# Row maxima written into the score stack by eight-byte DMAs, with head stacks that pass through DRAM

## The diff under test

Tokens are no longer taken in blocks of 128 but with a step: pass c of `max_scores` takes the queries 4q + c (q = 0..127) as its stationary operand, an access with a step of four float16 elements. Partition q then holds the maxima of the four queries 4q to 4q+3, which lie side by side in the row of `qs`; each part of the maxima goes there by one DMA of 128 pieces of eight bytes. `max_rows` on TensorE and `row_stack` on VectorE are gone, and `scores` waits for the DMA. The stacks are filled by six DMAs per group of four heads, out of a DRAM copy of the query and key parts that two DMAs per group write. The high part of the maxima is made by the same form of instruction as the low part.

```diff
-                nrow = sb(p1, "nrow", [P, 2, T, 2], F16)
-                ident16 = sb(p1, "ident16", [P, P], F16)
+                nrow = sb(p1, "nrow", [P, 2, 2, T], F16)
+                zero4 = sb(p1, "zero4", [P, T])
+                qs_v = qs[:].rearrange("p r (q t) -> p r t q", t=T)
...
                 def ring_max(h, c):
-                    return c if h == 0 else 5 * h - 1 + (c if c < 2 else c + 1)
+                    return T * h + c
...
+                        def store_parts(m, qk):
+                            sp.wait_ge(split_done, place[("QK", m, qk)] + 1)
+                            sp.dma_start(qk_d[m, qk], qk_hl[:, qk]).then_inc(qk_out[qk], 16)
+
                         def stacks(m):
-                            sp.wait_ge(split_done, place[("QK", m, 1)] + 1)
-                            for i in range(GH):
-                                h = GH * m + i
-                                r = h % RING
-                                wait(sp, st_full, 2 * (h - RING + 1))
-                                for tile, qk, parts in ((qs, 0, (0, 1, 0)), (ks, 1, (0, 0, 1))):
-                                    for j, part in enumerate(parts):
-                                        sp.dma_start(tile[HD * j:HD * j + HD, r, :],
-                                                     qk_hl[HD * i:HD * i + HD, qk, part, :]).then_inc(stack_in[r], 16)
+                            for qk in range(2):
+                                sp.wait_ge(qk_out[qk], 16 * (m + 1))
+                            wait(sp, st_full, 2 * GH * (m - 1))
+                            r0 = GH * m % RING
+                            for tile, qk, parts in ((qs, 0, (0, 1, 0)), (ks, 1, (0, 0, 1))):
+                                for j, part in enumerate(parts):
+                                    sp.dma_start(tile[HD * j:HD * j + HD, r0:r0 + GH, :],
+                                                 qk_d[m, qk].rearrange("(i d) l n -> d i l n", i=GH)[:, :, part, :]).then_inc(stack_in[m % 2], 16)
+
+                        def rows(h):
+                            sp.wait_ge(row_done, h + 1)
+                            wait(sp, st_full, 2 * (h - RING + 1))
+                            for part in range(2):
+                                sp.dma_start(qs[3 * HD + part:3 * HD + part + 1, h % RING, :], nrow[:, h % 2, part, :]).then_inc(row_in[h % 2], 16)
...
+                            if i == 1:
+                                store_parts(m + 2, 0)
+                            rows(s + 2)
+                            if i == 2:
+                                store_parts(m + 2, 1)
+                            if i == 3:
                                 stacks(m + 2)
...
-                            pe.matmul(ring_ps[:, ring_max(h, c) % 2, :], qs[0:3 * HD, h % RING, P * c:P * c + P],
+                            pe.matmul(ring_ps[:, ring_max(h, c) % 2, :], qs_v[0:3 * HD, h % RING, c, :],
                                       ks[0:3 * HD, h % RING, :], start=True, stop=True).then_inc(ring_full, 1)
-
-                        def max_rows(h):
-                            pe.wait_ge(row_done, h + 1)
-                            wait(pe, ring_free, ring_row(h) - 1)
-                            rows = ring_ps[:, ring_row(h) % 2, :].bitcast(F16)
-                            for c in range(T):
-                                mm = pe.transpose(rows[0:2, P * c:P * c + P], nrow[:, h % 2, c, :], ident16[:])
-                            mm.then_inc(ring_full, 1)
...
                             if c == 0:
-                                pe.wait_ge(ring_free, ring_row(h) + 1)
+                                pe.wait_ge(row_in[h % 2], 32 * (h // 2 + 1))
...
-                            dve.tensor_scalar(nrow[:, h % 2, :, 0], nmax[:, h % 2, :], 1.0 / ONES_ROW, None,
-                                              ALU.mult).then_inc(row_hi, 1)
+                            wait(dve, row_in[h % 2], 32 * (h // 2))
+                            dve.scalar_tensor_tensor(out=nrow[:, h % 2, 0, :], in0=nmax[:, h % 2, :], scalar=1.0 / ONES_ROW,
+                                                     in1=zero4[:], op0=ALU.mult, op1=ALU.add).then_inc(row_hi, 1)
...
-                        def row_stack(h):
-                            dve.wait_ge(ring_full, ring_row(h) + 1)
-                            rows = ring_ps[:, ring_row(h) % 2, :].bitcast(F16)
-                            dve.tensor_copy(qs[3 * HD:3 * HD + 2, h % RING, :], rows[0:2, 0:S]).then_inc(ring_free, 1)
...
-                                if m:
-                                    for h in range(GH * (m - 1), GH * m):
-                                        pool.wait_ge(stack_in[h % RING], 96 * (h // RING + 1))
+                                wait(pool, qk_out[qk], 16 * m)
```

More of the change, by code:

```diff
@@ L138, in hybrid_layer @@
     ctx_d = nc.dram_tensor("ctx_scratch", (B * G, T, P, P), F32).ap()
+    qk_d = nc.dram_tensor("qk_scratch", (B * G, 2, P, 2, S), F16).ap()
     x1_d = nc.dram_tensor("x1_scratch", (B * T, P, H), F32).ap()
@@ L303, in hybrid_layer @@
                 x0_in = [sem(f"x0_in{t}") for t in range(FIRST)]
-                stack_in = [sem(f"stack_in{r}") for r in range(RING)]
+                stack_in = [sem(f"stack_in{i}") for i in range(2)]
+                qk_out = [sem(f"qk_out{i}") for i in range(2)]
+                row_in = [sem(f"row_in{i}") for i in range(2)]
                 ctx_out = [sem(f"ctx_out{i}") for i in range(2)]
@@ L321, in ring_max @@
                 def ring_max(h, c):
-                    return c if h == 0 else 5 * h - 1 + (c if c < 2 else c + 1)
-                def ring_row(h):
-                    return 5 * h + 6 if h < TOT - 1 else 5 * TOT - 1
+                    return T * h + c
                 def turn_group(n):
@@ L390, in load_x @@
                             sp.dma_start(xt[:, n % 2], x_t[n // T, n % T]).then_inc(xt_in, 16)
-                        def stacks(m):
-                            sp.wait_ge(split_done, place[("QK", m, 1)] + 1)
-                            for i in range(GH):
-                                h = GH * m + i
-                                r = h % RING
-                                wait(sp, st_full, 2 * (h - RING + 1))
-                                for tile, qk, parts in ((qs, 0, (0, 1, 0)), (ks, 1, (0, 0, 1))):
-                                    for j, part in enumerate(parts):
-                                        sp.dma_start(tile[HD * j:HD * j + HD, r, :],
-                                                     qk_hl[HD * i:HD * i + HD, qk, part, :]).then_inc(stack_in[r], 16)
+                        def store_parts(m, qk):
+                            if m >= GROUPS:
+                                return
+                            sp.wait_ge(split_done, place[("QK", m, qk)] + 1)
+                            sp.dma_start(qk_d[m, qk], qk_hl[:, qk]).then_inc(qk_out[qk], 16)
+                        def stacks(m):
+                            if m >= GROUPS:
+                                return
+                            for qk in range(2):
[7 more added lines that the diff above has]
+                        def rows(h):
+                            if not live(h):
+                                return
+                            sp.wait_ge(row_done, h + 1)
+                            wait(sp, st_full, 2 * (h - RING + 1))
+                            for part in range(2):
+                                sp.dma_start(qs[3 * HD + part:3 * HD + part + 1, h % RING, :], nrow[:, h % 2, part, :]).then_inc(row_in[h % 2], 16)
                         def context(m):
@@ L408, in _ @@
                             sp.dma_start(x_first(t), x_t[t // T, t % T]).then_inc(x0_in[t], 16)
-                        stacks(0)
-                        stacks(1)
+                        for m in range(2):
+                            for qk in range(2):
+                                store_parts(m, qk)
+                            stacks(m)
                         for s in SLOTS:
@@ L416, in _ @@
                                 load_x(load_at[s])
-                            if i == 3 and m + 2 < GROUPS:
+                            if i == 1:
+                                store_parts(m + 2, 0)
+                            rows(s + 2)
+                            if i == 2:
+                                store_parts(m + 2, 1)
+                            if i == 3:
                                 stacks(m + 2)
-                            if i == 3 and m >= 1:
-                                context(m - 1)
+                                if m >= 1:
+                                    context(m - 1)
                         for i in range(2):
@@ L428, in max_scores @@
                                 return
-                            if c == 0:
-                                pe.wait_ge(stack_in[h % RING], 96 * (h // RING + 1))
+                            if c == 0 and h % GH == 0:
```

(34 more changed lines are left out.)

## The computation

```python
x = x + attn_a(layernorm(x), qkvw, qkvb, ow, ob)
...
def attn_a(x, ...):                       # HEADS = 32, hd = 32, B = 8, S = 512
    qkv = (x @ attn_qkvw + attn_qkvb).reshape(B, S, 3, HEADS, hd)
    scores = einsum('bhqd,bhkd->bhqk', q, k) * scale
    probs = softmax(scores, axis=-1)
    ctx = einsum('bhqk,bhkd->bhqd', probs, v)
```

## The kernel as it stood

| what | value |
|---|---|
| time, median of 3 runs | 3538.57 us (3536.8 to 3539.32) |
| the profiled execution: time, span | 3538.65 us, 3536.9 us |
| TensorE matmul (PE) busy | 3315.7 us, 94% |
| weight load (PEld), overlaps PE | 1731.0 us, 49% |
| VectorE (DVE) busy | 2195.5 us, 62% |
| ScalarE (ACT) busy | 1794.7 us, 51% |
| GpSimd (POOL) busy | 1852.7 us, 52% |

### One profiled run, no edit

The page is one execution under the profiler, slowest core; times in us unless marked ns, Lnnn a source line. Parts: engine busy times, 40 slices in busy tenths (PEclk is TensorE's granted clock), DMA queues, the critical chain, the costliest instruction groups (busy, mean ns, idle before and its releaser), DMA issues. The chain is left out here.

```text
span 3536.9 us, 65428 instructions
## 1 busy us (share of the span) xinstructions
PE 3315.7 (94%) x25288; PEld 1731.0 (49%) x25288; DVE 2195.5 (62%) x4099; ACT 1794.7 (51%) x2126; POOL 1852.7 (52%) x2065
## 2 busy tenths in 40 slices
PE   0899999999999999999999489999899999999999
PEld 0345555554555455555554245555455555554443
DVE  8377777777777777777777657776355555542311
ACT  3267767777767777777667421221244555552000
POOL 2266667666766767676666312222365555541422
PEclk9999999999999999999999689999999999999999
DMA  4011111111111111111111435553322222313533
GB/s 178 24 40 49 44 49 44 50 44 50 44 50 44 53 47 45 49 43 43 37 39 40 154 108 167 167 167 132 108 78 96 102 96 98 106 72 124 197 143 137
DMA packets 198225, 297.02 MB, mean 84 GB/s; under 512 B 33276, under 2 KB 147964, under 8 KB 196894
## 3 DMA queue, kind: packets, MB, share of 16 engines
q1 hardware_dynamic: 193246, 276.05, 24.0%
q10 hardware_dynamic: 4608, 16.78, 1.2%
q0 software_dynamic: 64, 0.01, 0.0%
HBM read 141.71 MB, written 100.67 MB: 69 GB/s over the span
## 5 line engine op out<-in xcount | busy, mean ns | idle before, releaser
L696 POOL TENSOR_TENSOR elo<-e,ehi 128x1024 f16<-128x1024 f32 x256 | 607.9, 2375 | 530.3 <-ACT ehi L558 530.3
L608 DVE TENSOR_REDUCE nmax<-ring_ps 128x1 f32<-128x512 f32 x1024 | 686.6, 688 | 313.8 <-PE ring_ps L432 287.9
L491 PE MATMUL proj_ps<-xnT,wqk 128*128 128x512 f16 x3072 | 749.1, 380 | 3.3 <-DVE xnT L659 2.5
L552 ACT ACTIVATE e<-st_ps,exp_scale 128x1024 f32<-128x1024 f32 x512 | 570.5, 1114 | 350.4 <-PE st_ps L452 293.4
L558 ACT ACTIVATE ehi<-st_ps,exp_scale 128x1024 f16<-128x1024 f32 x512 | 569.8, 1113 | 125.4 <-PE ctx_ps L472 123.1
L491 PEld LDWEIGHTS proj_ps<-xnT,wqk 128*128 128x128 f16 x3072 | 299.1, 97 | 373.6 <-issue 6.6
L1442 PE MATMUL f_ps<-wT,fxT 128*128 128x512 f16 x1920 | 435.5, 381 | 3.0 <-DMA fxT<-xT_scratch 3.0
L469 PE MATMUL ctx_ps<-v_sb,ehi 128*128 128x65 f16 x4096 | 375.3, 193 | 24.2 <-DVE sums L641 14.8
L452 PE MATMUL st_ps<-qs,ks 98*128 98x512 f16 x1024 | 392.0, 383 | 2.4 <-ACT ehi L558 2.3
L432 PE MATMUL ring_ps<-ks,qs 96*128 96x512 f16 x1024 | 389.0, 380 | 1.8 <-DVE nmax L608 1.5
L469 PEld LDWEIGHTS ctx_ps<-v_sb,ehi 128*128 128x128 f16 x4096 | 299.1, 98 | 181.8 <-DVE sums L641 72.2
(11 more groups left out here) (235 smaller groups left out, 4756.9 us busy)
## 6 DMA issues: line engine op xcount, KB each, us to landing
fxT<-xT_scratch SPq DMA_DIRECT2D x64, 512.0 KB, 3.5
qs<-qk_hl SPq DMA_DIRECT2D x768, 32.0 KB, 1.9
ks<-qk_hl SPq DMA_DIRECT2D x768, 32.0 KB, 1.9
ctx_scratch<-ctx SPq DMA_DIRECT2D x64, 256.0 KB, 2.5
ct<-ctx_scratch SPq DMA_DIRECT2D x32, 512.0 KB, 4.7
xb<-in_L_attn_a_x_dram SPq DMA_DIRECT2D x32, 512.0 KB, 4.4
x_scratch<-xb SPq DMA_DIRECT2D x32, 512.0 KB, 2.6
xT_scratch<-xT SPq DMA_DIRECT2D x32, 512.0 KB, 3.1
```

Source lines behind the costliest of these rows:

```text
L491: mm = pe.matmul(proj_ps[:], wqk[:, wp, c, H * qk + P * g:H * qk + P * g + P], xnT[:, b % 2, xp, c, :], start=(n == 0), stop=(n == 23))
L552: nc.scalar.activation(e32[:, half], st_ps[:, half], ACT.Exp, scale=exp_scale[:, 0:1]).then_inc(e32_done, 1)
L608: dve.tensor_reduce(nmax[:, h % 2, c:c + 1], ring_ps[:, ring_max(h, c) % 2, :], AX.X, ALU.max, negate=True).then_inc(ring_free, 1)
L696: nc.gpsimd.tensor_tensor(elo[:, h % 2, 2:4, :], e32[:, 1], ehi[:, h % 2, 2:4, :], ALU.subtract).then_inc(elo_pool, 1)
```

## Timing with the edit

The kernel now needs 2.9% less time.

The changed kernel takes 3433.20 us (3432.53 to 3434.76, 4 runs) against 3537.69 us (3536.63 to 3539.32) for the kernel before in the same comparison: 104.5 us less, a ratio of 0.9705 with a 95% interval of 0.969 to 0.972. The forecast was 3440 us.

The account below looks back on a forecast made before the run. The prediction took TensorE to set the pace in the slot loop, busy 891.5 of 900 us. Its sum was 3538.6 - 108 + 5 + 5, so about 3440 us, with a range of 3415 to 3490 us.

Parts of the forecast that it names:

- The price of what leaves: TensorE's slot loop: the four transposes of each head open a gap of 0.42 us, 108 us over 256 heads.
- VectorE's copy: Slot loop: VectorE's copy of the row goes too, but VectorE has slack; no saving was counted.
- The rows land in time: Two added DMAs a head, needed about 6.7 us later, are in time even at twice a stack DMA's 1.9 us.
- The stacks' detour is hidden: The stacks' way through DRAM is asked for more than a slot ahead, so it costs no time.
- the last heads: About 5 us less saving where the projections have run out and TensorE no longer sets the pace.
- new waits: Another 5 us less saving for waits that come up once the slot is shorter.
- The load with a step of four: Stepped weight load of the maxima's 1024 matmuls, expected to cost little or nothing; a packed load lasts 98 ns.
- the way to the other side: Stepped load several times slower, TensorE waiting some 0.15 us each: 154 us against 108 saved, near 3585 us; chance of slower 0.10.

## Looking back

### Why the prediction was right

The main cause of the 104.5 us is that TensorE, which is busy 99% of the attention's slot loop (a slot is one head's turn), no longer runs four transposes of two columns for each of 256 heads. With the transposes put back into the changed kernel, together with the waits they stand behind, it went from 3433.2 to 3538.8 us: 105.6 us, or 0.414 us a head.

**The price of what leaves.** The prediction read 0.42 us a head from the distance between the starts of the work around the transposes, 108 us in all. 105.6 us were measured. The transposes' own record in that slot says 0.38 us; the distance between neighbours says what they cost. It was read at one place: in 182 heads whose transposes follow six projection matmuls they open 0.41 us, and in 72 heads without projections there 0.49 us.

**VectorE's copy.** The prediction took the end of VectorE's copy of each row as worth nothing, since VectorE has slack, although it is worth the same 107 us in busy time. A dearer copy put back (175 us of work) cost 7.3 us, so the copy itself was worth an estimated 4 to 5 us at most, and the change gave most of its busy time back: the instruction that makes the high part of the maxima went from a median of 173 ns to 536 ns, and VectorE's busy time over the whole span fell by 24 us only. The instruction's new form is not the reason, since with the transposes put back the same instruction took 164 ns; the last section says with what the long ones coincide.

**The rows land in time.** The prediction allowed a head's maxima, now written into the query stack as rows by two DMAs, twice the 1.9 us of a stack DMA, out of a slot of 6.7 us. They land 2.5 us after the first is issued (2.0 us each), TensorE waits for them once in the loop, for 0.2 us, and 4.1 us are left at the median. With a further leg through DRAM, which kept SyncE, the engine that issues the DMAs, waiting for 3.3 us a head, the kernel took 3518.9 us.

**The stacks' detour is hidden.** The prediction held that the stacks, the copies of the query and key parts that the score matmuls read, may pass through DRAM because they are asked for early. It is so, and there is more to it. The detour shortens SyncE's work from 24 issues for each four heads to eight. With the 24 direct DMAs put back into the changed kernel it took 3959.8 us: 24 issues of about 0.6 us stood between one head's rows and the next, so that both rows and stacks came late, and TensorE's mean granted clock fell to 0.90 in the loop. The same 24 issues, half of them placed ahead of the wait for a row, took 3519.8 us. The prediction counted when DMAs leave and when they land, and not the time of the engine that issues them. That this did no harm is luck as far as the prediction goes: the change had taken care of it.

**The terms that were off.** The prediction took 5 us off for the last heads and 5 us for new waits. Of the first at most 2.4 us appear (105.6 of the 108 us), of the second nothing: TensorE's waits between 130 and 1800 us are 16.3 us where they were 17.2 us. In their place stand two terms that the sum did not have. The load with a step of four, "little or nothing" in the prediction, costs 5 to 7 us (113 against 96 ns a load; packed, the kernel takes 3427.8 us), or 5 to 7 ns a load where the way to the other side had 0.15 us. And the loop begins about 6 us earlier, most likely because GpSimd no longer waits (16.7 us once in the kernel before) for the stacks before it may write the next group's parts; the detour through DRAM alone took the kernel before from 3539.1 to 3532.7 us. 105.6 - 5.4 + 6.4 = 106.6 us against 104.5 measured; each term can be 1 to 1.5 us off, by which comparison it is taken from. The forecast of 3440 us is 7 us above the measured time because these two terms nearly cancel while the two deductions are mostly missing.

The Trainium skill (SBUF — State Buffer, section Door 1: The DMA port swizzle) says that SBUF is read in lines of 16 bytes and that full speed needs at least two accesses to a line. The loads agree in part: a step of 16 bytes, one access to a line, is slowest (143 ns), but a step of eight bytes, with two, is already slower than packed (113 against 96 ns); only the step of two elements, four bytes, is free (97 ns).

**Why four small transposes cost 0.41 us.** One narrow transpose put back cost 0.246 us a head, each further one 0.056 us, and four with loads of 128 columns 0.243 us together. The two-column load is not started ahead of its matmul (2 ns at the median after projections, where the wide load starts 186 to 214 ns ahead), nor is the load behind it (4 against 54 ns), and that is about the 0.19 us by which the first narrow one is dearer. The Trainium skill (TensorE: Matmul & The Clock Gate, section Weight-path perf modes) says that the fast weight load is used for loads of 128 columns that are not float32; the runs agree that such loads are the cheap ones here (62.0 us for four a head against 105.6 us), but no run shows the mode itself.

### What to carry to other kernels

Where one engine is busy 99% of a stage, price what leaves its stream by the distance between the starts of its neighbours, with and without it. On TensorE, ask of a load of few columns whether it and the load behind it are still started ahead; here they were not, and four two-column transposes cost 0.41 us a head. Work moved to DMAs is free only if the time to issue it is: add up the issues per slot on the issuing queue, in the order in which they stand, and ask which urgent DMA stands behind a wait or a block of others. Fewer, larger DMAs by way of DRAM can be the better choice even though they move more bytes, as they were here (3433.2 us against 3519.8 us for the better order of the direct ones).

### What the runs showed of the hardware that was not expected

- A DMA issue kept SyncE busy for about 0.6 us (median 0.59) in a row of direct stack DMAs of 32 KB each; 24 of them between one head's rows and the next cost the changed kernel 526.6 us.
- The stationary load grew with its step: 96 ns packed, 97 ns at four bytes, 113 ns at eight, 143 ns at sixteen; in the time of the kernel 0, 5 to 7 and 28 us for 1024 loads.
- A row stored from SBUF to DRAM landed 3.2 us after its issue, where the same row written straight to SBUF landed in 2.0 us (medians, 1000 to 1100 us).
- An instruction on VectorE for four elements per partition, the one that makes the high part of the maxima, took 536 ns at the median (161 to 1003) in the changed kernel, where the same form right behind it took 162 ns. 234 of its 256 executions lasted over 200 ns, and every one of these ended 14 to 22 ns after an instruction of GpSimd had ended, as in the two lines below (1047.71 and 1047.69 us). With the transposes put back, when the two engines meet at other times, 71 of the 256 were that long, and they ended the same way. It looks as if VectorE is held until GpSimd is done; no run moved GpSimd's work to test it.

```profile
1046.92 0.79 DVE L628 SCALAR_TENSOR_TENSOR nrow<-nmax,zero 128x4 f16<-128x4 f32 x1
```

```profile
1046.53 1.16 POOL L756 TENSOR_TENSOR qk_hl<-stage,qk_hl 128x512 f16<-128x512 f32 x1
```
